# Gate product taken from the unnormalised rows, with a centred gate matrix; maximum taken negated

## The edit

The gate matrix has the mean of each of its columns taken off once, at the start. The gate product then runs on x2 itself, and 1/deviation multiplies the product as it leaves PSUM. The pass that made hn and the tile hn are gone. Transposes, their copy and the gate product move from s-5 to s-4; the logits are still taken at s-5, now ahead of x2. The maximum is reduced with its sign changed in one instruction, in the row and the column stage.

```diff
+            for c in range(KC):
+                last = nc.tensor.matmul(ps_p[0][:, 0:E], ones[:, :], gw_sb[:, c, :], start=(c == 0), stop=(c == KC - 1))
+            last.then_inc(gate_sums, 1)
+            pe.wait_ge(gate_centred, 1)
...
-                q = s.plus(-5)
-                if q.valid:
-                    need(pe, hn_ready, q.index + 1)
+                q = s.plus(-4)
+                if q.valid:
+                    need(pe, x2_ready, q.index + 1)
                     need(pe, hT_done, q.index)
-                    four_transposes(ps_p[2], hn[:, q.par]).then_inc(hT_ready, 1)
+                    four_transposes(ps_p[2], x2_st[:, q.par]).then_inc(hT_ready, 1)
...
-                q = s.plus(-5)
+                q = s.plus(-4)
                 if q.valid:
                     need(pe, hT_done, q.index + 1)
                     need(pe, lg_ready, q.index)
...
+            dve.wait_ge(gate_sums, 1)
+            nc.vector.scalar_tensor_tensor(gw_sb[:, :, :], ps_p[0][:, 0:E].unsqueeze(1).broadcast_to([P, KC, E]),
+                                           -1.0 / C, gw_sb[:, :, :], ALU.mult, ALU.add).then_inc(gate_centred, 1)
...
-                link(nc.vector.tensor_reduce(mx[:, :], sc[:, :, :], AX_X, ALU.max))
-                nc.vector.tensor_scalar(mx[:, :], mx[:, :], -1.0, None, ALU.mult).then_inc(mx_done, 1)
+                nc.vector.tensor_reduce(mx[:, :], sc[:, :, :], AX_X, ALU.max, negate=True).then_inc(mx_done, 1)
...
             def logits(q):
                 need(dve, g_ready, q.index + 1)
+                need(dve, rstd2, q.index + 1)
                 need(dve, lg_stored[q.par], 32 * q.turn)
-                nc.vector.tensor_tensor(
-                    lg_st[:, q.par], ps_p[3][:, 0:TT * E].rearrange("p (t e) -> p t e", t=TT),
-                    gb_sb[:, :].unsqueeze(1).broadcast_to([P, TT, E]), ALU.add).then_inc(lg_ready, 1)
+                settle(dve)
+                for t in range(TT):
+                    last = nc.vector.scalar_tensor_tensor(lg_st[:, q.par, t, :], ps_p[3][:, E * t:E * t + E],
+                                                          rstd[:, q.par, t:t + 1], gb_sb[:, :], ALU.mult, ALU.add)
+                last.then_inc(lg_ready, 1)
...
-                q = s.plus(-4)
-                if q.valid:
-                    need(dve, rstd2, q.index + 1)
-                    need(dve, hT_ready, q.index - 1)
-                    centred(hn[:, q.par], x2_st[:, q.par], 1, TT, hn_ready)
+                q = s.plus(-5)
+                if q.valid:
+                    logits(q)
                 q = s.plus(-3)
                 if q.valid:
                     need(dve, xr_load[q.par], 16 * (q.turn + 1))
                     need(dve, x2_stored[q.par], 32 * q.turn)
+                    need(dve, hT_ready, q.index - 1)
                     need(dve, y_ready, q.index + 1)
...
-                    stats(x2_st[:, q.par], 1, TT, stat2)
-                q = s.plus(-5)
-                if q.valid:
-                    logits(q)
+                    stats(x2_st[:, q.par], q.par, TT, stat2)
```

More of the change, by code:

```diff
@@ L263, in metaformer_kernel @@
             x2_st = sba("x2_st", [P, 2, TT, C])
-            hn = sba("hn", [P, 2, TT, C])
             oT_sb = sba("oT_sb", [P, 2, ST])
@@ L329, in metaformer_kernel @@
         oT_ready, oT_done, y_ready, x2_ready = sem("oT_ready"), sem("oT_done"), sem("y_ready"), sem("x2_ready")
-        stat2, eps2, rstd2, hn_ready = sem("stat2"), sem("eps2"), sem("rstd2"), sem("hn_ready")
+        stat2, eps2, rstd2 = sem("stat2"), sem("eps2"), sem("rstd2")
+        gate_sums, gate_centred = sem("gate_sums"), sem("gate_centred")
         hT_ready, hT_done, g_ready, lg_ready = sem("hT_ready"), sem("hT_done"), sem("g_ready"), sem("lg_ready")
@@ L1173, in by_columns @@
                     if s.s == SUMS:
+                        need(dve, g_ready, s.index - 3)
                         slots(i)
@@ L1390, in by_columns @@
                 if q.valid:
-                    inverse_deviation(1, TT, stat2, q.index, 1e-5, eps2, rstd2)
+                    inverse_deviation(q.par, TT, stat2, q.index, 1e-5, eps2, rstd2)
                 q = s.plus(1)
```

## The computation

```python
x = x + conv_ref(_ln_c(x), ...)          # row attention, column attention, 5x5 lepe, Wo
t = _to_tokens(x)
t = t + ffn_ref(_ln_t(t), gate_w, gate_b, w1, b1, w2, b2)

def _ln_t(v, eps=1e-5):
    m = jnp.mean(v, axis=-1, keepdims=True)
    s = jnp.var(v, axis=-1, keepdims=True)
    return (v - m) / jnp.sqrt(s + eps)

logits = x @ gate_w + gate_b             # in ffn_ref, x is the normalised row
probs = softmax(logits); idx = argmax(probs)
```

## Where the time went without the edit

| what | value |
|---|---|
| time, median of 3 | 4888.87 us (4887.21 to 4895.04) |
| the profiled execution's time | 4882.21 us |
| its span | 4880.5 us |
| TensorE busy over the span | 4196.9 us (86%) |
| VectorE / ScalarE / GpSimd busy | 3327.4 / 2614.5 / 2167.2 us |
| mean granted TensorE clock | 0.934 of full |
| column stage: maximum, mean of one | 1220 ns |
| column stage: rstd on GpSimd, mean of one | 730 ns |
| column stage: logits on VectorE, mean of one | 167 ns |

### Its profile

The page is one execution under the profiler, slowest core; times in us unless marked ns, Lnnn a source line. Parts: engine busy times, 40 slices in busy tenths (PEclk is TensorE's granted clock), DMA queues, the critical chain, the costliest instruction groups (busy, mean ns, idle before and its releaser), DMA issues.

```text
span 4880.5 us, 136792 instructions
## 1 busy us (share of the span) xinstructions
PE 4196.9 (86%) x53840; PEld 3754.3 (77%) x53840; DVE 3327.4 (68%) x6277; ACT 2614.5 (54%) x6569; POOL 2167.2 (44%) x2266
## 2 busy tenths in 40 slices
PE   7999999999877668878877785499999999999996
PEld 6878778878666657777777774498898898988996
DVE  5767666767522228777888796377777777777776
ACT  4767666767622227666656673254454454544552
POOL 2222222222000005567666676456565565655665
PEclk9999999999888879988888897799999999999998
DMA  6767767777567767666556653122313313132000
GB/s 174 209 197 208 197 197 200 205 199 209 176 195 242 224 203 206 184 184 186 170 129 180 188 127 105 59 76 74 109 48 109 108 48 112 46 107 102 13 0 1
DMA packets 808436, 696.24 MB, mean 143 GB/s; under 512 B 384440, under 2 KB 756560, under 8 KB 799424
## 3 DMA queue, kind: packets, MB, share of 16 engines
q1 hardware_dynamic: 615488, 510.49, 35.9%
q0 software_dynamic: 60288, 144.59, 8.6%
q10 hardware_dynamic: 132096, 33.56, 3.1%
HBM read 645.79 MB, written 292.67 MB: 192 GB/s over the span
## 4 chain that ended last, share of the span: by engine, by line
PE 59%; issue 11%; DVE 10%; DMA 7%; POOL 6%; ACT 4%; SPq 2%; ACTq 1%; DVEq 0%; POOLq 0%
PE ps_t L794 12%; PE ps_s L777 11%; PE ps_p L655 9%; PE ps_s L595 4%; PE ps_t L607 4%; PE ps_p L662 4%; DMA tok_g<-slot_table,slots_of 3%; PE ps_p L687 3%; PE ps_p L719 3%; PE ps_s L687 2%; PE ps_p L627 2%; ACT r_q L848 2%; POOL slot_table L1358 2%; PE ps_t L619 1%; PE ps_t L687 1%
## 5 line engine op out<-in xcount | busy, mean ns | idle before, releaser
L794 PE MATMUL ps_t<-w2x,h_high 128*128 128x256 f32 x4544 | 844.6, 287 | 26.5 <-DVE h_low L1256 26.5
L794 PEld LDWEIGHTS ps_t<-w2x,h_high 128*128 128x128 f32 x4544 | 716.9, 193 | 40.1 <-DVE h_low L1256 33.8
L794 PE MATMUL ps_t<-w2x,h_low 128*128 128x256 f32 x2272 | 646.0, 284 | 0.0
L934 ACT ACTIVATE h_raw<-ps_s,w1x 128x512 f32<-128x512 f32 x568 | 390.9, 688 | 451.8 <-PE ps_s L777 435.0
L777 PE MATMUL ps_s<-fT_high,w1x 128*128 128x512 f32 x2272 | 619.0, 394 | 6.8 <-issue 4.3
L1256 DVE TENSOR_TENSOR h_low<-h_raw,h_high 128x512 fp32r<-128x512 f32 x568 | 383.5, 687 | 338.0 <-ACT h_high L937 338.0
L817 ACT ACTIVATE c_ex<-c_sc,c_max 128x64 f32<-128x64 f32 x2048 | 502.6, 334 | 119.2 <-issue 72.1
L817 ACT ACTIVATE r_ex<-r_sc,r_max 128x64 f32<-128x64 f32 x2048 | 503.0, 335 | 46.0 <-DVE r_max L996 43.4
L777 PEld LDWEIGHTS ps_s<-fT_high,w1x 128*128 128x128 f32 x2272 | 423.0, 188 | 101.3 <-issue 8.1
L1445 POOL DMA_INDIRECT xg<-out,tok_g x300 | 314.9, 1050 | 401.8 <-DVE yo L1244 217.7
L1373 POOL TENSOR_TENSOR xb_st<-x_in,bo_sb 128x512 f32<-128x512 f32 x128 | 163.7, 1279 | 643.5 <-DMA x_in<-in_x 643.5
(11 more groups left out here) (168 smaller groups left out, 9593.1 us busy)
## 6 DMA issues: line engine op xcount, KB each, us to landing
band<-in_bands SPq DMA_DIRECT2D x64, 768.0 KB, 4.3
v_rows<-v_st SPq DMA_DIRECT2D x256, 132.0 KB, 2.9
v_in<-v_rows SPq DMA_DIRECT2D x128, 264.0 KB, 3.4
x_in<-in_x SPq DMA_DIRECT2D x128, 256.0 KB, 3.9
xb_rows<-xb_st SPq DMA_DIRECT2D x256, 128.0 KB, 3.5
q_cols<-r_q SPq DMA_DIRECT2D x128, 256.0 KB, 3.0
k_cols<-r_k SPq DMA_DIRECT2D x128, 256.0 KB, 3.7
lepe_rows<-big ACTq DMA_DIRECT2D x64, 512.0 KB, 7.7
```

The source lines that it names most:

```text
L794: last = nc.tensor.matmul(ps_t[:, C * i:C * i + C], x_[:, f, rows], w2_hl[par][w_][:, f, :], start=(k == 0), stop=(k == 3 * FB - 1))
L934: nc.scalar.activation(h_raw[:, f, :], ps_s[:, f % 2, :], ACT.Relu, bias=b1_sb[par][:, f:f + 1]).then_inc(relu_done, 1)
```

## On the chip

About level: a run takes 0.15% less time than it did.

The changed kernel takes 4879.68 us in the median of 20 runs (4868.96 to 4888.69), the kernel before 4887.03 us (20 runs). The ratio is 0.9985, 95% interval 0.9979 to 0.9992: faster by 0.15%, where 1.4% was forecast. A second measurement later in the study gave 0.9984 (0.9974 to 0.9995).

The account below looks back on a forecast made before the run. The prediction took VectorE to bound the column stage, apart from DMA stops; 54 us from scatter steps plus 20 from the others, less a few for tighter meetings, made 70 us, so 4820 us, 4765 to 4865 in 8 of 10 cases.

Parts of the forecast that it names:

- VectorE is the bound of the column stage.: Column stage: VectorE, busy 438 of 550 us and holding almost all the chain of waits, bounds it apart from DMA stops.
- the forecast relief: Column stage: VectorE loses 144.3 us of hn passes and 49.4 of sign change, gains some 20; about 170 us lighter.
- 77 steps with scatters fall from about 9.0 to 8.3 us: Column stage: the 77 or so steps with table scatters shorten to GpSimd's 8.3 us, a gain of 54 us.
- The floor of 8.3 us: Column stage: GpSimd's own work and gaps in a step with three table scatters need 8.3 us.
- The others by perhaps 0.4 us: Column stage: the steps without scatters shorten by perhaps 0.4 us each, a gain of 20 us.
- The seven stops for a DMA, 71 us, stay.: Column stage: VectorE's seven stops for a DMA, 71 us together, are not shortened by the change.
- TensorE's 7.2 us a step: Column stage: TensorE is busy 79% of a 9.16 us step, 7.2 us; 7.8 with gaps left in.
- I give the row stage nothing.: Row stage: it loses its sign change too, but its TensorE is over 90% busy, so no gain was counted.
- The rival named, a gate product that waits for the logits of its own step.: Column stage: TensorE held up 0.7 us a step more than VectorE gives back, about 4910 us; slower overall had 0.04.

## Afterwards

### Why the prediction was wrong

The forecast was 4820 us, a gain of 70 us, all from a lighter VectorE in the column stage. Measured were 7 us, ratio 0.9985.

**The main cause.** VectorE's load was hardly on the path of the column stage. With a dead pass of the same shape put back in the place of the one that made hn, 104 us of VectorE's work, the changed kernel lost about 4 us (0.9994 of before, 0.9984 to 1.0004, against 0.9985, 0.9979 to 0.9992). So the relief could not bring the forecast 70.

The 7 us that were gained are what is left of two parts that pull against each other. Reducing the maximum with its sign changed gains 0.29% alone (ratio 0.9971, 0.9962 to 0.9980), by the traces mostly in the row stage: 1252 and 1250 us without it, 1240 to 1246 us in eight traces with it. The gate part loses 0.25% alone (1.0025, 1.0015 to 1.0034).

Where the column stage's time went can be added up. From before to the changed kernel TensorE's idle time fell from 261 to 238 us (248 in a second trace of the change), and its busy time rose by 32 us (15). It was busy at 1.2 GHz for 216 us (189) instead of 174, and half of that rise, 21 us (8), is by this estimate lost to the clock; 11 us (7) are not accounted for. This is a sum and not a cause. The lighter VectorE is not shown to be behind it, since with the dead pass put back idle was 239 us and busy at the lower clock 208 all the same. That such time costs the kernel is shown by 64 dead transposes an image in TensorE's waits: with them it ran 20 us *faster* than the change, at 0.9942, with 136 us busy at the lower clock. The kernel before had 174 us of it too, and might gain by the same means; that was not tried.

**"VectorE is the bound of the column stage."** This step failed. It was read from 438 us busy in 550 and from a chain of waits followed through two steps. That chain, in the kernel before, was on GpSimd for its first 7.4 us, up to 1/deviation, and only from there on VectorE (start, duration, what):

```profile
2298.94 1.11 POOL c_k L1399
...
2305.49 0.73 POOL rstd L1352
2306.30 0.05 issue
2306.35 0.12 DVE hn L1027
```

Its steps were 7 and 8 of an image, of the few where VectorE was late. There the change did gain at step 7, about 0.5 us in both traces of it, and at step 8 about 0.3 us in one and nothing in the other. The sign change, 49 us of the forecast relief, alone took VectorE's load in the column stage from 953 to 916 us and the stage from 1201.1 to 1196.8. The stage has other owners in turn: GpSimd with the scatters, the load of the next image (about 10 us an image), the router's sums on VectorE (in three steps of an image TensorE waits 2.1, 3.9 and 4.4 us behind them after the change, 2.5, 3.6 and 4.7 before), and a stall of nearly 4 us of TensorE at the restart of the loop.

**"77 steps with scatters fall from about 9.0 to 8.3 us", 54 us.** This term failed with it. The floor of 8.3 us was right: GpSimd's cycle is 8.25 us in the trace. The 9.0 were not, and 77 was too many: the stage has 62 steps with three scatters, and in the kernel before they took 8.28 us in the median, from one staging of q to the next, 43 of them under 8.4, so these stood on the floor already. In the changed kernel the median is 8.23. The long ones among the rest are mostly at the load of the next image and at the same few steps of each, and together they did not shorten.

**"The others by perhaps 0.4 us", 20 us.** In image 0, undisturbed steps went from 6.8-7.2 to 6.5-6.9 us, so 0.3 is fair for those. But other steps of the image stalled in the middle of TensorE's scores with nothing to wait for that the profile shows, and its 16 steps took 158.6 and 157.2 us in the two traces of the change, 157.7 before: no gain.

**"The seven stops for a DMA, 71 us, stay."** Right in effect, and more general than put: VectorE's wait moved from the residual input x_r, 71.4 us, to the store of the logits, 53.9 us, and with four logits buffers back to x_r with 71.5 us.

**The clock was taken as given.** TensorE's 7.2 us a step were taken from the trace as they were, with no term for its speed after a wait. The mean clock of the stage is 0.887 of full before, and 0.874 and 0.882 after. What a lower clock costs was thus a term put at nothing; in the first trace of the change it is 21 us more than before, in the second 8.

**"I give the row stage nothing."** Wrong. TensorE's row step is 9.48 us in the median before and after, but the sign change, 0.17 us by itself, took up to 1.27 us beside GpSimd's addition, in 24 of 128 steps over 0.4 us, and so held up the exponentials and now and then TensorE. With it gone 7 steps instead of 29 take 9.55 to 11 us, and the row stage is about 9 us shorter (1242.9 and 1241.7 us in two traces, 1251.8 before).

**The rival named, a gate product that waits for the logits of its own step.** Such waits are there: 40.7 us, nearly all at the load of the next image, where TensorE waited for v before. The kernel with the new arithmetic in the old order was no faster (1.0014), but there GpSimd had to wait for the logits, so this doesn't clear the new order. A gate product with a PSUM bank of its own, which would loosen the wait, was not tried.

**What stays open.** Why the gate part by itself loses 12 us rather than nothing. In the one trace of it the column stage had 32 us less idle, 45 us more busy at the lower clock (22 us lost), and a further rest of some 26 us in TensorE's recorded busy time, of which the trace doesn't tell how much is work and how much is matmuls missing from one record or modelled longer.

### What to carry to other kernels

Before an engine's relief is priced, time the steps of its stage one by one over a whole period, not two of them: a chain of waits through two steps names the owner of those two. A cheap test of whether a load is on the path is to put it back as dead work (here 104 us of VectorE's cost 4). Look at TensorE's clock behind its waits: here the work behind a wait of 4.4 us ran at half clock. That too has a cheap test: put dead matmuls into the waits and see whether the kernel gets faster (here 0.4%). Tiny instructions between a maximum and its exponentials are worth folding away: here one of 0.17 us took up to 1.27 us beside a GpSimd instruction.

### What was not expected of the hardware

- Dead work made the kernel faster: 448 extra matmuls of 128 columns, placed in waits, took 20 us off; 512 spread over all steps cost 5 us, where their own time at full clock is some 56 us.
- A VectorE instruction of 0.17 us lasted up to 1.27 us beside a GpSimd addition of 1.26 us; in the row stage all 24 that took over 0.4 us ended 29 to 35 ns after such an addition.
- TensorE of the changed kernel stopped for 3.7 to 4.1 us in the first scores after most restarts of the loop, for 2.5 to 3.4 us in the scores just ahead of the stop for the image's load, and at times for about 1 to 1.5 us in the middle of a run of scores, with no semaphore between ("issue" in the waits: 60.6 us in the column stage after, 56.9 before).
